# A new order of VectorE's work between attention and the expert layer

**Trace summary.** How to read it: one execution, slowest core, us unless ns; L and a number is a source line. 1 busy time by engine, 2 the same in 40 slices (tenths; PEclk the granted TensorE clock), 3 DMA queues, 4 the chain that set the end, 5 groups by cost and what they waited for, 6 DMA issues and landing times.

```text
span 154.0 us, 4436 instructions
## 1 busy us (share of the span) xinstructions
PE 146.6 (95%) x1698; PEld 123.5 (80%) x1698; DVE 100.6 (65%) x254; ACT 89.5 (58%) x211; POOL 79.1 (51%) x108
## 2 busy tenths in 40 slices
PE   6999998999999999999799999999999999999991
PEld 1477773789687888888577689989899999999980
DVE  1957958856876774768878737498666656556401
ACT  3484348346666675563537245778978968374311
POOL 8900003589398633319954697902989774251000
PEclk9999999999999999999999999999999999999999
DMA  5999924996000062000000016960053000000002
GB/s 157 263 404 339 393 115 130 368 372 222 6 0 4 4 203 76 4 4 4 4 0 4 2 45 227 314 235 0 2 161 115 0 2 4 0 0 0 0 4 85
DMA packets 10902, 16.47 MB, mean 107 GB/s; under 512 B 705, under 2 KB 6658, under 8 KB 10882
## 3 DMA queue, kind: packets, MB, share of 16 engines
q1 hardware_dynamic: 10592, 16.00, 31.0%
q10 hardware_dynamic: 290, 0.18, 0.4%
HBM read 15.86 MB, written 0.33 MB: 105 GB/s over the span
## 4 chain that ended last, share of the span: by engine, by line
PE 67%; DVE 12%; ACT 8%; POOL 6%; issue 5%; DVEq 0%; ACTq 0%; POOLq 0%
PE ps L388 9%; PE ps L390 7%; PE ps L389 7%; PE ps L790 5%; PE ps L788 5%; PE ps L787 5%; PE ps L636 4%; PE ps L536 4%; POOL exp_lo L1087 3%; PE ps L489 3%; PE ps L617 3%; ACT hid_hi L982 2%; PE ps L545 2%; PE ps L519 2%; PE ps L396 2%
## 5 line engine op out<-in xcount | busy, mean ns | idle before, releaser
L1087 POOL TENSOR_TENSOR exp_lo<-raw,exp_hi 128x512 fp32r<-128x512 f32 x30 | 38.4, 1307 | 17.5 <-ACT exp_hi L940 16.2
L982 ACT ACTIVATE hid_hi<-relu 128x320 fp32r<-128x320 f32 x32 | 14.9, 466 | 11.2 <-DVE relu L1425 9.5
L388 PE MATMUL ps<-xT_hi,exp_hi 128*128 128x320 f32 (+2 forms) x66 | 20.8, 314 | 0.2
L389 PE MATMUL ps<-xT_lo,exp_hi 128*128 128x320 f32 (+2 forms) x66 | 20.3, 307 | 0.0
L390 PE MATMUL ps<-xT_hi,exp_lo 128*128 128x320 f32 (+2 forms) x66 | 20.2, 307 | 0.0
L787 PE MATMUL ps<-hid_hi,exp_hi 128*128 128x320 f32 x64 | 20.0, 313 | 0.1
L790 PE MATMUL ps<-hid_hi,exp_lo 128*128 128x320 f32 x64 | 19.8, 309 | 0.0
L788 PE MATMUL ps<-hid_lo,exp_hi 128*128 128x320 f32 x64 | 19.8, 309 | 0.0
L940 ACT ACTIVATE exp_hi<-raw 128x512 fp32r<-128x512 f32 x32 | 19.0, 619 | 0.0
L1434 DVE TENSOR_TENSOR hid_lo<-ps,hid_hi 128x320 fp32r<-128x320 f32 x24 | 11.8, 492 | 7.9 <-ACT ps L983 7.6
L1079 POOL TENSOR_TENSOR prob<-prob,ssum 128x240 f32<-128x240 f32 x12 | 7.4, 619 | 15.6 <-DVE ssum L1283 15.5
(11 more groups left out here) (184 smaller groups left out, 350.9 us busy)
## 6 DMA issues: line engine op xcount, KB each, us to landing
raw<-in_W SPq DMA_DIRECT2D x16, 512.0 KB, 6.5
qkv_raw<-in_w_qkv SPq DMA_DIRECT2D x6, 512.0 KB, 11.3
w_s<-in_w SPq DMA_DIRECT2D x3, 640.0 KB, 6.9
raw<-in_w_out SPq DMA_DIRECT2D x1, 1024.0 KB
rows_s<-in_rows SPq DMA_DIRECT2D x1, 384.0 KB, 10.9
xw_s<-in_xw SPq DMA_DIRECT2D x1, 256.0 KB, 2.8
xw_s<-in_xw SPq DMA_DIRECT2D x1, 224.0 KB, 3.1
consts_s<-in_consts SPq DMA_DIRECT2D x1, 170.0 KB, 10.9
```

The costliest lines, as they stand in the source:

```text
L388: pe.matmul(dst, w_hi, x_hi, start=(start and i == 0), stop=False)
L389: pe.matmul(dst, w_hi, x_lo, start=False, stop=False)
L982: act.activation(hid_hi[:, n % (2 * HK), :], relu[:, n % (2 * HK), :], ACT.Square).then_inc(hid_high, 1)
L1087: pool.tensor_tensor(exp_lo[:, slot, a], raw[:, j % RAW_SLOTS, a], exp_hi[:, slot, a].bitcast(F32), ALU.subtract).then_inc(raw_low_pool, 1)
```

**Starting point.**

| | before |
|---|---|
| median of 3 runs | 155.75 us (155.36 to 156.03) |
| profiled execution: its time | 155.84 us |
| profiled execution: its span | 154.0 us |
| TensorE busy | 146.6 us (95%) |
| VectorE busy | 100.6 us (65%) |
| GpSimd busy | 79.1 us (51%) |
| granted TensorE clock, all 40 slices | 9 (0.9 of full speed or more) |

**Task.**

```python
# h: (64, 5, 256) from the tokenizer
def attn(x):                      # x = layernorm(h)
    q, k, v = heads(x @ w_qkv)    # 32 heads of 32
    o = softmax(q @ k.T * scale) @ v
    o = merge(o) @ w_out + b_out
    return layernorm(o, eps=1e-6) * ln_gamma + ln_beta
h = h + attn(layernorm(h))
x = layernorm(h)
p = softmax(x @ Wg)               # best 2 of 8 experts, renormalised
h = h + sum_e combine_e * (relu(x @ W1[e]) ** 2 @ W2[e])
```

**Patch.** On VectorE, `centred(0)` moves from unit 9 to unit 10, `residual_moments(0)` goes ahead of the split of unit 11, `residual(1)` ahead of the statistics of stack 2, and `residual_moments(1)` ahead of `residual(2)`. On TensorE, the output product of unit 10 goes ahead of unit 11's product with the values; every output product begins with its four matmuls of the higher part and waits for the lower part only ahead of the other two; stack 1's residual is added right behind stack 0's; the matmuls of zeros go from 3, 6, 3, 3 to 2, 6, 2, 1 and partly to other places. `product_high` and `product_rest` get arguments for the first and last flag. The arithmetic stays.

```diff
-TAIL_WARM = (3, 6, 3, 3)
+TAIL_WARM = (2, 6, 2, 1)
...
+                a = slice(P * s, P * (s + 1))
+                pairs = [((att_hi[:, hc, a], att_lo[:, hc, a]), (wout_hi[:, hc, :], wout_lo[:, hc, :]))
+                         for hc in (2 * p, 2 * p + 1)]
                 pe.wait_ge(att_high, u + 1)
+                product_high(pe, dst, pairs, start=False)
                 pe.wait_ge(att_low, u + 1)
-                a = slice(P * s, P * (s + 1))
-                mm = product(pe, dst, [((att_hi[:, hc, a], att_lo[:, hc, a]), (wout_hi[:, hc, :], wout_lo[:, hc, :]))
-                                       for hc in (2 * p, 2 * p + 1)], start=False, stop=(u == last_unit[s]))
+                mm = product_rest(pe, dst, pairs, stop=(u == last_unit[s]))
...
-            keep_warm(TAIL_WARM[0], ACC_BANK[0])
-
...
+            out_project(UNITS - 2)
             pv(UNITS - 1)
-            out_project(UNITS - 2)
+            keep_warm(TAIL_WARM[0], SCORE_BANK)
             out_project(UNITS - 1)
             add_residual(0)
-            pe.wait_ge(out_read, 2)
+            add_residual(1)
             keep_warm(TAIL_WARM[1], SHARE_BANK[0])
-            add_residual(1)
             add_residual(2)
             keep_warm(TAIL_WARM[2], SHARE_BANK[0])
             turn(1, 0, TURN_BANK[0])
...
                 elif u == 9:
                     out_stats(0)
                     out_mean(0)
+                elif u == 10:
                     centred(0)
             out_stats(1)
             attended(UNITS - 2)
             turn_probs(UNITS - 1)
             out_mean(1)
             residual(0)
+            residual_moments(0)
             attended(UNITS - 1)
             centred(1)
-            residual_moments(0)
+            residual(1)
             out_stats(2)
             out_mean(2)
             centred(2)
-            residual(1)
+            residual_moments(1)
             residual(2)
-            residual_moments(1)
             residual_moments(2)
             normalize(3, 0)
```

More of the change, by code:

```diff
@@ L391, in product, with product_high, product_rest @@
             return last
-        def product_high(pe, dst, pairs):
+        def product_high(pe, dst, pairs, start=True):
             for i, ((w_hi, w_lo), (x_hi, x_lo)) in enumerate(pairs):
-                pe.matmul(dst, w_hi, x_hi, start=(i == 0), stop=False)
+                pe.matmul(dst, w_hi, x_hi, start=(start and i == 0), stop=False)
                 pe.matmul(dst, w_hi, x_lo, start=False, stop=False)
-        def product_rest(pe, dst, pairs):
+        def product_rest(pe, dst, pairs, stop=True):
             for i, ((w_hi, w_lo), (x_hi, x_lo)) in enumerate(pairs):
-                last = pe.matmul(dst, w_lo, x_hi, start=False, stop=(i == len(pairs) - 1))
+                last = pe.matmul(dst, w_lo, x_hi, start=False, stop=(stop and i == len(pairs) - 1))
             return last
```

**Forecast.** Bound by a chain through all engines, from unit 11's split to the turn that lets the experts begin. The last row's 1.4 us, less 0.15 for unseen waits, gives 1.25 off 155.75: 154.5 us, range 153.9 to 155.4.

**After the run.** Run time went down by 1.2%.

| | before | after |
|---|---|---|
| median | 156.03 us (155.36 to 157.75, 5 runs) | 154.39 us (154.28 to 154.62, 5 runs) |
| ratio after to before | | 0.9877 (95% interval 0.983 to 0.9925) |
| span of the profiled execution | 154.0 us | 152.4 us |
| TensorE busy | 146.6 us (95%) | 145.1 us (95%) |
| VectorE busy | 100.6 us (65%) | 100.6 us (66%) |

The kernel became 1.2% faster. VectorE does the same 100.6 us of work in both; what moved is when it is done.

What follows compares the result with a forecast made beforehand.

Steps and rivals of the forecast that it cites:

- The step from the start of the experts' work to the end: Experts' products and gate, from 88.08 us, follow in fixed order; the chain's gain should reach the end nearly whole.
- The move of `centred(0)`: VectorE, behind unit 10's reciprocal: 0.48 us falls into a 0.50 us idle stretch; about 0.27 us is left as gain.
- unit 10's output product ahead of unit 11's product with the values: TensorE's order: lets about 0.25 us of the 0.27 us last to unit 11's split.
- Stack 2's statistics: On VectorE, start at about 82.05 in place of 82.56: 0.5 us gained; last output product ends some 0.65 us earlier.
- The larger gain: GpSimd: stack 1's last root starts near 83.8, not 85.41, under `residual(2)`; stack 2's then waits only for its own moments.
- The last row: Last normalised row on VectorE starts at about 85.75 in place of 87.18, 1.4 us earlier.
- the start of stack 2's last root: On GpSimd, near 84.8, waiting for stack 2's own moments alone; the root ends at about 85.7.
- the last root's own steps: Stack 2's last root on GpSimd: from near 84.8 to about 85.7, the last normalised row starting at about 85.75.
- The allowance of 0.15 us: Taken off the 1.4 us at the last normalised row for waits not seen, leaving 1.25 us.
- The way to a slower kernel: TensorE's granted clock falls, first two microseconds of products behind 88.08 take twice as long: 156.5 us; chance of slower 0.05.

**Why the prediction was right.**

The times of this section are counted from one operation on VectorE, the maximum of attention's unit 9, which starts at 70.68 us in the trace of before and at 70.24 in that of after and stands just ahead of VectorE's changed part. The rows lie in three stacks, 0 to 2. For each, VectorE first takes the statistics of attention's output, and a first root on GpSimd follows. Then VectorE makes the sum with the residual (`residual`) and its moments (`residual_moments`, mean and variance), GpSimd the last inverse root, that of the variance, and VectorE the normalised row; stack 2's is the last, and the experts wait for it.

The main cause of the gain is VectorE's order behind unit 9: with it alone, the last normalised row started 0.93 us earlier; with TensorE's new order alone it started 0.10 us later; with both, 1.19 us earlier. VectorE now makes the moments of stack 0 in a stretch of 0.83 us in which it had waited, and those of stack 1 while GpSimd makes stack 2's first root. That takes stack 1's moments out of VectorE's own work between stack 2's sum and its moments, worth 0.40 us, and lets stack 2's last root find GpSimd free, worth 0.37 us. Stack 2's sum starts 0.55 us earlier, to which the earlier statistics contribute 0.46. The last root itself takes 0.13 us more.

The prediction's total, 1.25 us earlier and 154.5 us, met 154.39 us measured, and the trace gives 1.16 us at the end of the span. That the time itself fits to 0.11 us is in part luck: 1.25 us were taken off 155.75 us, the median of three executions, and over five it was 156.03. The medians, 156.03 and 154.39, lie 1.64 us apart; between the two profiled executions 0.44 us lie in the start of the program, which the change does not touch. The step from the start of the experts' work to the end held: 1.12 us were gained at the experts' first product (88.08 less 70.68 is 17.40 before, 86.52 less 70.24 is 16.28 after) and 1.16 at the end. Nothing was given back in 66 us of experts' work.

Point by point:

- The move of `centred(0)`, an operation of 0.48 us, into an idle stretch was priced at 0.27 us. Unit 10's maximum starts 0.21 us earlier in the count, and putting it back alone cost 0.22 us at the last row. Right, a little too high.
- It was said that with unit 10's output product ahead of unit 11's product with the values, 0.25 us of that last to unit 11's split (of the heads' result into a higher and a lower part). It was 0.17 us (10.41 to 10.24), and the reason given was wrong: with TensorE's order of before and VectorE's new one, the split starts at 10.20. VectorE's gain lasts by itself, and TensorE's new order costs 0.04 us there.
- Stack 2's statistics were to start 0.5 us earlier, because the output product no longer waits for the lower part and two operations on VectorE stand ahead of it. Measured: 0.46 us (11.88 to 11.42), with the product's end 0.61 us earlier (from 82.53 less 70.68 to 81.48 less 70.24) where 0.65 was said.
- The larger gain was to come from stack 1's moments made ahead of stack 2's sum, so that GpSimd's root for stack 1 is out of the way of stack 2's. The order was the right one: putting these moments back behind the sum, and only that, cost 0.64 us. The prediction told it as GpSimd's gain; of the 0.64 us, 0.41 were lost on VectorE, whose moments of stack 2 came that much later. It gave no value to the freeing of stack 2's first root from stack 0's last one; the run with TensorE's order alone shows it. There, stack 2's mean was ready 0.47 us before its root could start.
- The last row was to start 1.4 us earlier, less 0.15 us for waits that were not seen. It was 1.19. The mis-sized term is the start of stack 2's last root, put at 84.8, which is 14.12 in the count; it was 14.32. Stack 2's moments were ready only at 14.22, and GpSimd had ended stack 1's root at 14.23, so a faster GpSimd step there would hardly have helped. VectorE needs 1.16 us from the start of stack 2's sum to the end of its moments; in the rows of before, the moments that follow that sum (stack 1's, which do not read it) end 1.03 us behind its start (84.29 to 85.32). Whether the prediction took that spacing, it does not say. Another 0.04 us are the last root's own steps: 0.99 us from its start to the last row, where 0.95 was said. The allowance of 0.15 us covered most of both.
- The way to a slower kernel, a fall of TensorE's clock through four fewer matmuls of zeros, did not occur. The granted clock is 1.00 in the two stretches around the experts' begin. By columns: stretch, busy time of TensorE, of its weight loads, of VectorE, ScalarE and GpSimd, then the clock; the kernel after.

```profile
79.56:86.90 7.34, 7.23 (x93) 5.12 (x93) 6.21 (x19) 3.87 (x9) 4.82 (x11) 1.00 0.01 3
86.90:96.40 9.50, 9.49 (x69) 8.70 (x68) 5.13 (x24) 4.69 (x12) 8.41 (x8) 1.00 0.51 154
```

The part of TensorE is worth nothing alone, where the experts' first product even started 0.27 us later, and 0.26 us on top of VectorE's order (15.57 to 15.31). An earlier operand helps only when the engine behind it is free to use it. With VectorE's old order GpSimd was still held by stack 0. The moves of stack 0's moments and of stack 1's sum on VectorE were not tried one by one.

**What to carry to other kernels.**

Where a small engine takes its work in program order (here GpSimd with roots of 0.8 us), ask for each of its items not only when its own operand is ready but when the operand of the item before it is. Ask the same of the engine that makes these operands: moving a 0.6 us statistic ahead of an unrelated sum, into a wait, was worth 0.64 us, of which 0.41 lay on the engine that makes it and the rest in the queue of the engine that reads it. Price a part of a change together with the parts that free its consumer: the early output product gave nothing alone and 0.26 us with the others. To measure a change of 1% in a kernel whose start scatters by more than that, count the traces from an instruction ahead of which the change shows nothing.

**What the runs showed of the hardware.**

**The start of the program scatters, and with it the time.** TensorE's first instructions in the kernel before, from its timeline: six matmuls of zeros, the first convolution, three matmuls of zeros, later a part of the third convolution, and much later six matmuls of zeros of the same shape.

```profile
1.17 2.74 PE L489 MATMUL ps<-zeros 128*128 128x512 bf16 x6 [1.17 <-DVE zeros L1132]
3.84 1.86 PE L500 MATMUL ps<-xw_s 23*64 23x448 f32 x16
5.63 0.82 PE L489 MATMUL ps<-zeros 128*128 128x512 bf16 x3
...
16.54 3.40 PE L545 MATMUL ps<-h,w_s 128*128 128x320 f32 x12
...
83.08 1.46 PE L489 MATMUL ps<-zeros 128*128 128x512 bf16 x6
```

The kernel after, the two convolutions:

```profile
3.84 1.39 PE L500 MATMUL ps<-xw_s 23*64 23x448 f32 x16
...
16.06 3.40 PE L545 MATMUL ps<-h,w_s 128*128 128x320 f32 x12
```

The kernel with `centred(0)` put back, whose instructions here are the same again:

```profile
3.84 2.10 PE L500 MATMUL ps<-xw_s 23*64 23x448 f32 x16
5.87 1.46 PE L489 MATMUL ps<-zeros 128*128 128x512 bf16 x3
7.26 4.09 PE L519 MATMUL ps<-h,w_s 128*64 128x192 f32 x32
```

The same 16 matmuls take 1.39, 1.86 and 2.10 us. The three matmuls of zeros behind them take 0.82 us or 1.46, and the second convolution (L519) 4.09 us where before and after it took 2.82. The six matmuls of zeros show two paces for one shape: 2.74 us at the start of all three executions, 1.46 us at 83.08, so 0.21 us less for each. The two durations of the three matmuls of zeros lie 0.64 us apart, the same 0.21 us for each. So TensorE came to its faster pace at another moment in each execution, after the same instructions. That looks like its two levels, 1.2 and 2.4 GHz, but only the durations show it: the granted clock in the profile reads 1.00 from the first microsecond on in all three. The different start accounts for the 0.44 us between the profiles of before and after and for about 2 us of the one with `centred(0)` put back. The Trainium skill says of this, in "TensorE: Matmul & The Clock Gate", section "What's actually happening", that the number of slow matmuls at the start varies from run to run; the durations in these traces agree. What decides the moment, no run here shows.

**GpSimd's smallest step can take twice as long beside one kind of VectorE operation.** The one-column step of the inverse root took 0.19 us in most rows and 0.38 us in the kernel after at 83.46, 0.16 us behind the start of `residual(2)`, which reads two tensors in SBUF. By the starts alone the next step followed 0.46 us behind it (83.92), where it follows 0.27 us behind a step of 0.19 (84.66 to 84.93 with stack 1's moments put back). It took the same 0.38 us with VectorE's order alone and with `centred(0)` put back, under the same operation; with stack 1's moments put back it did not fall under a `residual` and took 0.19. Beside `centred(2)`, one of whose two tensors lies in PSUM, it stayed at 0.19 (82.39). Two rows are not so simple: with TensorE's order alone a step that began 0.03 us behind the start of `residual(1)` (83.25 and 83.22) took 0.19, and stack 2's last step in the kernel after took 0.28 (84.56) beside `normalize`, which reads one tensor. The Trainium skill names a contention that fits most rows in "GPSIMD Engine Reference", section 1, "Specifications": GpSimd shares its SBUF interfaces with VectorE, with contention when a VectorE instruction has two SBUF inputs or is in a 2-port mode. That this is the cause was not tried by itself. The rows add a price: the 0.19 us on stack 1's step cost next to nothing, since stack 2's moments came no earlier, while from the start of stack 2's last root to the last row it took 0.99 us instead of 0.86, on the chain.
